# Key weights ahead of query weights, and later loads and statistics for three quarters of x

**Profiler page.** One profiled execution on the slowest core, in us unless ns is written; L12 is line 12 of the kernel. 1 busy time (PEld: TensorE's weight loads), 2 busy tenths in 40 slices (PEclk: granted clock), 3 DMA queues, 4 the chain that ended last, 5 costly groups with the idle time before them and its releaser, 6 DMA issues. The chain is left out here.

```text
span 1072.4 us, 25493 instructions
## 1 busy us (share of the span) xinstructions
PE 969.7 (90%) x7822; PEld 778.6 (73%) x7822; DVE 866.7 (81%) x3530; ACT 673.0 (63%) x1053; POOL 550.2 (51%) x484
## 2 busy tenths in 40 slices
PE   5589898988898888989889888899999999999998
PEld 4467677777676776777777765588888888888886
DVE  4789998889898998988889977777777777777775
ACT  3046464465464554645546545588888888888886
POOL 2148766667476675765666755733334433333340
PEclk9989998999999999999999998999999999999999
DMA  9523423425234243342342520000000000000000
GB/s 275 129 62 83 101 62 86 96 61 118 63 85 96 61 109 72 77 103 62 81 100 63 118 63 3 1 11 11 11 10 10 10 10 10 20 10 10 10 11 20
DMA packets 36755, 64.08 MB, mean 60 GB/s; under 512 B 7780, under 2 KB 22148, under 8 KB 36676
## 3 DMA queue, kind: packets, MB, share of 16 engines
q1 hardware_dynamic: 33460, 62.17, 24.7%
q10 hardware_dynamic: 3216, 1.07, 0.4%
HBM read 7.64 MB, written 4.19 MB: 11 GB/s over the span
## 5 line engine op out<-in xcount | busy, mean ns | idle before, releaser
L564 DVE CUSTOM_DVE_ANT_0 scores_q<-scores_q,mask 128x128 f32<-128x128 f32 x1008 | 323.3, 392 | 3.6 <-PE scores_q L877 2.6
L665 DVE TENSOR_TENSOR Qstack<-probs,Qstack 128x512 fp32r<-128x512 f32 x256 | 178.9, 700 | 88.9 <-ACT probs L504 87.5
L445 ACT ACTIVATE probs<-scores_k 128x1536 f32<-128x1536 f32 x126 | 183.2, 1454 | 71.5 <-PE scores_k L892 70.6
L972 PE MATMUL bank<-Qstack 128*128 128x512 f32 x768 | 217.5, 391 | 3.2 <-DVE Qstack L665 2.9
L320 POOL TENSOR_SCALAR_AFFINE_SELECT probs<-probs 128x512 f32<-128x512 f32 x256 | 176.3, 713 | 60.1 <-ACT probs L445 59.5
L972 PEld LDWEIGHTS bank<-Qstack 128*128 128x128 f32 x768 | 142.7, 188 | 37.6 <-issue 4.9
L502 ACT ACTIVATE Qstack<-scores_q,b_col 128x512 fp32r<-128x512 f32 x192 | 132.5, 690 | 39.9 <-PE scores_q L965 25.1
L435 ACT ACTIVATE O<-bank 128x256 f32<-128x256 f32 x128 | 45.9, 383 | 172.1 <-PE bank L906 168.8
L564 DVE DVE_READ_ACCUMULATOR2_ANT qmax<- 128x1 f32 x1024 | 141.9, 139 | 0.7
L329 POOL TENSOR_TENSOR probs<-probs 128x512 f32<-128x512 f32 x96 | 132.3, 1392 | 2.7
L504 ACT ACTIVATE probs<-scores_q,b_col 128x512 f32<-128x512 f32 x192 | 130.8, 681 | 0.0
(11 more groups left out here) (161 smaller groups left out, 1812.3 us busy)
## 6 DMA issues: line engine op xcount, KB each, us to landing
Qstack<-q_hi SPq DMA_DIRECT2D x256, 128.0 KB, 2.4
Qstack<-q_lo SPq DMA_DIRECT2D x128, 128.0 KB, 2.3
out<-probs SPq DMA_DIRECT2D x16, 256.0 KB, 2.3
w_raw<-in_L_ffn_w SPq DMA_DIRECT2D x1, 1024.0 KB, 10.7
X<-in_L_attn_x_bld SPq DMA_DIRECT2D x1, 768.0 KB, 6.9
probs<-in_L_attn_Wq SPq DMA_DIRECT2D x1, 512.0 KB, 4.6
probs<-in_L_attn_Wout SPq DMA_DIRECT2D x1, 512.0 KB, 8.3
Qstack<-m_hi ACTq DMA_DIRECT2D x32, 16.0 KB, 2.1
```

The lines of the kernel that those rows point to most:

```text
L445: act.activation(Pr[(NG * u + t) % PR][:, 0:PG], bank[:, :, :].rearrange("p a q -> p (a q)"), ACT.Exp).then_inc(exp_done, 1)
L564: ins = dve.tensor_tensor_reduce(part, part, late, 1.0, MASKED, ALU.add, ALU.max, qmax[:, G * t + j, min(a_, 1):min(a_, 1) + 1])
L665: dve.tensor_tensor(h_lo[k % NH], hid[k % NH], h_hi[k % NH].bitcast(F32), ALU.subtract).then_inc(hlo_done, 1)
L972: ins = pe.matmul(sum_banks[u][:, :], ws[:, k, :], hs[k % NH], start=(k == 0 and m == 0), stop=(k == HC - 1 and m == 2))
```

**Starting point.**

| what | value |
|---|---|
| time, median of 3 runs | 1073.17 us (1071.52 to 1073.99) |
| span of the profiled execution | 1072.4 us |
| TensorE busy | 969.7 us, 90% |
| VectorE busy | 866.7 us, 81% |
| ScalarE busy | 673.0 us, 63% |
| GpSimd busy | 550.2 us, 51% |

**Computes.**

```python
def attention(x):                       # x is layer-normed
    q = einsum('bld,dhk->blhk', x, Wq)              # 16 heads of 64
    latent = einsum('bld,dc->blc', x, Wkv_down)     # 32 wide
    k = einsum('blc,chk->blhk', latent, Wk_up)
    v = einsum('blc,chk->blhk', latent, Wv_up)
    attn = softmax(where(causal, q @ k / sqrt(64), min))
    return einsum('bqhd,hdo->bqo', attn @ v, Wout)
def experts(x):                         # x is layer-normed, 8 experts
    gates = softmax(rmsnorm(x @ gate_w.T + gate_b) / 0.5)
    g, idx = top_k(gates, 1)
    norm_g = g / (g + 1e-6)
    y = sum over hidden units of all experts: gelu(x @ w1 + b1) @ w2 + b2
    return (y * norm_g).sum(experts)
x = x + attention(layernorm(x))
x = x + experts(layernorm(x))
```

**Patch.** The loads of Wk_up and Wv_up are issued ahead of Wq, and TensorE transposes them first; ScalarE copies Wq's transposes after the first copies of x. The loads of tiles 16 to 31, 32 to 47 and 48 to 63 are issued behind the query stacks of batch 1, 2 and 3, and the expert weights behind those of batch 4. The statistics of tiles 4 to 15 come after the low part of batch 0's queries. Those of tiles 16 to 63, in pieces of eight, come at two places in each of the steps 0, 1 and 2, with the power on GpSimd at the end of the same step. The maxima of batch 0's first head group come ahead of the low part of batch 1's queries.

```diff
--- before.py
+++ after.py
@@ -107,7 +107,7 @@
         wq_in, wk_in, wo_in, lat_in, ffn_in = sem("wq_in"), sem("wk_in"), sem("wo_in"), sem("lat_in"), sem("ffn_in")
         consts, zeroed = sem("consts"), sem("zeroed")
         masks_set, ones_set, selects_begun, shuffles_begun = sem("masks_set"), sem("ones_set"), sem("selects_begun"), sem("shuffles_begun")
-        k_zeroed, wT_ready, wT_copied, v_copied = sem("k_zeroed"), sem("wT_ready"), sem("wT_copied"), sem("v_copied")
+        k_zeroed, kvT_ready, qT_ready, wT_copied, v_copied = sem("k_zeroed"), sem("kvT_ready"), sem("qT_ready"), sem("wT_copied"), sem("v_copied")
         A_ready, A_copied, vo_ready, vo_copied = sem("A_ready"), sem("A_copied"), sem("vo_ready"), sem("vo_copied")
         var_ready, rstd_done = sem("var_ready"), sem("rstd_done")
         maxima_begun = sem("maxima_begun")
@@ -233,21 +233,24 @@
         with nc.Block() as block:
             @block.sync
             def _(sp):
+                def load_x(n):
+                    sp.dma_start(X[:, SQ * n:SQ * n + SQ, :], x_tiles[:, SQ * n:SQ * n + SQ, :]).then_inc(x_in[n + 1], 16)
+
                 sp.dma_start(X[:, 0:FIRST, :], x_tiles[:, 0:FIRST, :]).then_inc(x_in[0], 16)
-                sp.dma_start(wq_sb, Wq.rearrange("d h k -> d (h k)")).then_inc(wq_in, 16)
                 sp.dma_start(wk_sb, Wk_up.rearrange("c h k -> c (h k)")).then_inc(wk_in, 16)
                 sp.dma_start(wv_sb, Wv_up.rearrange("c h k -> c (h k)")).then_inc(wk_in, 16)
+                sp.dma_start(wq_sb, Wq.rearrange("d h k -> d (h k)")).then_inc(wq_in, 16)
                 sp.dma_start(X[:, FIRST:SQ, :], x_tiles[:, FIRST:SQ, :]).then_inc(x_in[1], 16)
                 sp.dma_start(wo_sb, Wout.rearrange("(g a) k o -> (a k) g o", a=2)).then_inc(wo_in, 16)
-                for n in range(1, 4):
-                    sp.dma_start(X[:, SQ * n:SQ * n + SQ, :], x_tiles[:, SQ * n:SQ * n + SQ, :]).then_inc(x_in[n + 1], 16)
-                sp.dma_start(w1_raw[:, :, :], w1.rearrange("e d f -> d e f")).then_inc(ffn_in, 16)
-                sp.dma_start(w2_raw[:, :, :], w2.rearrange("e (a p) d -> p (e a) d", p=P)).then_inc(ffn_in, 16)
-                sp.dma_start(gw[:, :], gate_w).then_inc(gw_in, 16)
-                sp.dma_start(gate_rows[:, 0, :], gate_b.rearrange("(o e) -> o e", o=1)).then_inc(gw_in, 16)
-                sp.dma_start(gate_rows[:, 1, :], rms_w.rearrange("(o e) -> o e", o=1)).then_inc(gw_in, 16)
-                sp.dma_start(b2_rows[:, :], b2).then_inc(b2_in, 16)
-                sp.dma_start(b1_rows[:, :], b1.rearrange("e (a p) -> (e a) p", p=P)).then_inc(b1_in, 16)
+
+                def load_ffn():
+                    sp.dma_start(w1_raw[:, :, :], w1.rearrange("e d f -> d e f")).then_inc(ffn_in, 16)
+                    sp.dma_start(w2_raw[:, :, :], w2.rearrange("e (a p) d -> p (e a) d", p=P)).then_inc(ffn_in, 16)
+                    sp.dma_start(gw[:, :], gate_w).then_inc(gw_in, 16)
+                    sp.dma_start(gate_rows[:, 0, :], gate_b.rearrange("(o e) -> o e", o=1)).then_inc(gw_in, 16)
+                    sp.dma_start(gate_rows[:, 1, :], rms_w.rearrange("(o e) -> o e", o=1)).then_inc(gw_in, 16)
+                    sp.dma_start(b2_rows[:, :], b2).then_inc(b2_in, 16)
+                    sp.dma_start(b1_rows[:, :], b1.rearrange("e (a p) -> (e a) p", p=P)).then_inc(b1_in, 16)
 
                 def stack_q(b, r, u):
 
@@ -260,10 +263,15 @@
 
                 stack_q(0, 0, 0)
                 stack_q(1, 0, 1)
+                load_x(1)
 
                 def step(i, r, u, ahead):
                     if ahead >= 2:
                         stack_q(i + 2, *turn(r, u, 2))
+                    if not later(i, 2):
+                        load_x(i + 2)
+                    elif not later(i, 3):
+                        load_ffn()
                 batches(sp, step)
 
 
@@ -309,7 +317,6 @@
                 low_xT(0)
                 root(FIRST, SQ - FIRST, 2)
                 low_xT(1)
-                root(SQ, SQ, 4)
 
                 def mask_probs(b, t, u):
                     pool.wait_ge(exp_done, NG * b + t + 1)
@@ -361,8 +368,8 @@
                     sum_probs(i, 1, u)
                     sum_probs(i, 2, u)
                     mask_probs(i, 3, u)
-                    if isinstance(i, int) and i in (1, 2):
-                        root(SQ * (i + 1), SQ, 4 * i + 3)
+                    if not later(i, 3):
+                        root(SQ * (i + 1), SQ, 2 * i + 4)
                 batches(pool, step)
                 divide(B - 1)
 
@@ -378,15 +385,17 @@
             @block.scalar
             def _(act):
                 act.dma_start(wlat[:, :], Wkv).then_inc(lat_in, 16)
-                act.wait_ge(wT_ready, 1)
+                act.wait_ge(kvT_ready, 1)
                 act.wait_ge(k_zeroed, 1)
-                act.wait_ge(zeroed, 7)
-                act.activation(wqT, SB_[:, 0:2, :].rearrange("p a (g d) -> p (a g) d", d=D), ACT.Copy).then_inc(wT_copied, 1)
                 for s in range(2):
                     half = slice(HD * s, HD * s + HD)
                     act.activation(wkT[half, :, s, :], SB_[half, 2, 0:H // 2 * C].rearrange("p (g c) -> p g c", c=C),
                                    ACT.Copy).then_inc(wT_copied, 1)
                 act.activation(wvT, SB_[:, 2, H // 2 * C:H * C].rearrange("p (g c) -> p g c", c=C), ACT.Copy).then_inc(v_copied, 1)
+
+                def copy_wq():
+                    act.wait_ge(qT_ready, 1)
+                    act.activation(wqT, SB_[:, 0:2, :].rearrange("p a (g d) -> p (a g) d", d=D), ACT.Copy).then_inc(wT_copied, 1)
 
                 def copy_A():
                     act.wait_ge(A_ready, 1)
@@ -445,6 +454,7 @@
                     act.activation(Pr[(NG * u + t) % PR][:, 0:PG], bank[:, :, :].rearrange("p a q -> p (a q)"), ACT.Exp).then_inc(exp_done, 1)
 
                 copy_xT(0)
+                copy_wq()
                 high_latents(0, 0)
                 copy_A()
                 high_queries(0, None)
@@ -708,27 +718,23 @@
                 normalize(0)
                 normalize(1)
                 low_latents(0, 0)
-                token_stats(1, 1, FIRST, SQ - FIRST)
                 dve.wait_ge(A_copied, 1)
                 dve.tensor_tensor(A_lo[:, :, :].rearrange("p h c -> p (h c)"), A_full,
                                   A_hi[:, :, :].rearrange("p h c -> p (h c)").bitcast(F32), ALU.subtract).then_inc(A_lo_done, 1)
                 low_queries(0)
-                token_stats(2, 2, SQ, SQ // 2)
+                token_stats(1, 1, FIRST, SQ - FIRST)
                 low_latents(1, 1)
-                token_stats(3, 2, SQ + SQ // 2, SQ // 2)
-                token_stats(4, 3, 2 * SQ, SQ // 2)
+                dve.wait_ge(consts, 3)
+                maxima(0, 0)
                 low_queries(1)
                 dve.wait_ge(rstd_done, 2)
                 normalize(2)
-                dve.wait_ge(consts, 3)
-                for t in range(NG):
+                for t in range(1, NG):
                     maxima(0, t)
                 split_max(0, 0, 0)
 
-                def late_stats(p):
-
-                    first = 2 * SQ + SQ // 2 + SQ // 4 * p
-                    token_stats(5 + p, 1 + first // SQ, first, SQ // 4)
+                def late_stats(n, half):
+                    token_stats(2 * n + half, 1 + n, SQ * n + SQ // 2 * half, SQ // 2)
 
                 def step(i, r, u, ahead):
                     if later(i, 1):
@@ -738,9 +744,8 @@
                             maxima(i + 1, t)
                         if t == 0 and later(i, 1):
                             spread_sums(i - 1)
-                        if t == 0 and not later(i, 1):
-                            for p in range(3):
-                                late_stats(p)
+                        if t == 2 and not later(i, 3):
+                            late_stats(i + 1, 0)
                         if t == 0 and ahead >= 2:
                             low_latents(i + 2, (u + 2) % NBUF)
                         if t == 2 and ahead >= 2:
@@ -767,7 +772,7 @@
                             dve.wait_ge(rstd_done, 5)
                         normalize(i + 3)
                     if not later(i, 3):
-                        late_stats(3 + i)
+                        late_stats(i + 1, 1)
                 batches(dve, step)
                 invert_sums(B - 1)
                 spread_sums(B - 1)
@@ -804,15 +809,18 @@
             def _(pe):
 
                 pe.wait_ge(consts, 1)
-                pe.wait_ge(wq_in, 16)
-                for g in range(H // 2):
-                    pe.transpose(SB_[:, g // 4, g % 4 * D:g % 4 * D + D], wq_sb[:, g * P:g * P + P], ident[:, :])
                 pe.wait_ge(wk_in, 32)
                 for v, w in enumerate((wk_sb, wv_sb)):
                     for g in range(H // 2):
                         at = (v * H // 2 + g) * C
                         ins = pe.transpose(SB_[:, 2, at:at + C], w[:, g * P:g * P + P], ident[0:C, 0:C])
```

(9 more changed lines are left out.)

**Effect.** Run time went up by 1.2%.

| | before | changed |
|---|---|---|
| median, us | 1073.58 (4 runs, 1071.52 to 1078.86) | 1087.39 (4 runs, 1083.99 to 1090.61) |
| span of the profiled execution, us | 1072.4 | 1088.9 (its own time 1090.61) |
| mean granted TensorE clock in it | 0.981 | 0.959 |

The ratio is 1.0121 with a 95% interval from 1.0088 to 1.0155: the changed kernel is 1.2% slower, about 13 us. Where these 13 us lie is best read from one marker that occurs once per batch, the GpSimd subtraction that writes xT_lo for batch i + 2 at the head of step i. Before, the markers that open steps 0 to 4 stand at 55.19, 79.45, 98.38, 117.48 and 136.42 us. In the profile after they stand at 49.65, 76.72, 101.21, 125.84 and 149.77. So the start won 5.5 us, and steps 0 to 3 lost 2.8, 5.6, 5.5 and 5.0.

The account below looks back on a forecast made before the run. The expert part's TensorE chain was taken to set the end, so only its begin could move. Terms 4.1 + 2.0 - 5.6 - 0.3 gave 0.2 us faster; with some work hidden, 1.2 us faster: 1072.0 us, range 1067.5 to 1077.5.

Parts of the forecast that it names:

- The expert chain keeps its place and only its begin moves: Expert part: its TensorE chain sets the kernel's end, so the change can only move when that chain begins.
- The start wins 4.1 us: Prologue: earlier query stacks and maxima bring the second group of maxima to 38.9 us in place of 43.0.
- Step 0 wins 2 us: Step 0: three small statistics pieces in its middle become one large, 2 us won, as VectorE rarely waits there.
- Steps 1 and 2 lose 2.8 us each: Steps 1 and 2: two large pieces replace one small, 3.4 us more on VectorE; about 2.8 of each shows, 5.6 lost.
- Part of the added work hides in VectorE's wait for the sums: Steps: some added statistics may fit in VectorE's wait, so 1.2 us faster was taken in place of 0.2.
- The loads cost 0 to 1 us: Steps: 1 MB loads run beside the stacks of the maxima, for which TensorE waits already; 0 to 1 us allowed.
- The case against the forecast: Steps: each of three loads delays the stacked maxima by 1 to 2 us, statistics show fully; about 1077 us.

**Why the prediction was wrong.**

The main cause of the loss is that the statistics of 24 tiles (16 to 39) left the start, where VectorE had time, for steps 1 and 2, which VectorE already filled: each of the two now has 16 tiles in place of four. (Tiles 40 to 63 had their statistics in steps 0 to 2 before, too.) With all loads ahead of the query stacks and the new start, the kernel took 1072.56 us with the statistics at their old places and 1084.01 with them at the new ones: 11.5 of the 13.8 us between the medians. What the late loads cost, less the earlier start that they allow, is the 3.4 us from 1084.01 to 1087.39; the intervals of these two overlap.

In the traces, steps 0 to 3 lost 18.9 us in all: 11.1 by the statistics, 7.1 by the late loads and 0.7 by the new start, if the three are put in one after the other in the order new start, statistics, late loads. In another order the shares could differ. The late loads with the statistics at their old places were not run; with one of the two pieces of each step left out and the loads late, steps 0 to 3 still took 92.8 us, against 81.2 before.

- The expert chain keeps its place and only its begin moves: right. The last batch marker moved by 16.7 us and the span by 16.5.
- The start wins 4.1 us: right, and a little more. Step 0 opened 5.5 us earlier, and the second group of maxima began at 37.51 us in place of 43.00. With the later loads and the statistics put back and only the new start kept, step 0 opened 2.8 us earlier and 1.3 us were left in the time (1072.56 against 1073.88 us), within the noise: there the query stacks again stand behind the loads.
- Step 0 wins 2 us, because three small pieces become one large: wrong, it lost 2.8 us. Two things failed. The small piece at the end of step 0 also became a large one, which the sum left out; VectorE's work in the step fell by 0.8 us (20.76 to 19.96) and not by 2. And the pieces were counted and not placed: the old ones stood behind the first group of maxima, the new one stands ahead of the last, and TensorE waited 5.7 us there in place of 2.6; with the piece moved to the end of the step, step 0 took 24.8 us in place of 27.1. Set beside each other, the runs put 1.1 of the 2.8 us to the statistics, 1.0 to the late loads and 0.7 to the new start. The granted clock of 0.68 over the step, in place of 0.86, isn't mainly the work of the statistics: it had fallen in the start already, at 36 us, and with the statistics at their old places it was 0.70.
- Steps 1 and 2 lose 2.8 us each: the mechanism was right, the size half. They lost 5.6 and 5.5. This is the largest term that was mis-sized. The piece in the middle of the step costs 3.4 us and not 2.4, as its addition waits for a GpSimd operation (1.13 us in place of 0.17); with the 1.0 us more of the piece at the end about 4.5 us are added to each step (VectorE's busy time rose by 4.1 and 4.6), against 0.5 us that were free. And TensorE's clock was left out: in step 1 the transposition came 3.1 us later, and the sums and weighted sums behind it took 5.58 us in place of 3.17, at a clock of 0.50 for most of it. Another place in the step did not help where the loads stood first: 24 us a step with the piece in the middle, 24.3 and 25.3 with it at the end. Beside the late loads the same move won 6.0 us (1081.37 in place of 1087.39), for a reason that isn't shown.
- Part of the added work hides in VectorE's wait for the sums: wrong. VectorE was busy 18.41 of 18.93 us in step 1, so there was half a microsecond to hide in.
- The loads cost 0 to 1 us: wrong in the trace, where they cost 7.1: 1.0 in step 0, 0.6 in each of steps 1 and 2, and 5.0 in step 3, which has no statistics. There the stacks of the maxima landed after 6.6 and 7.5 us beside 2 MB of expert weights; with these weights loaded first the step took 18.93 us. In the medians this is 2.8 us and not certain, as the intervals overlap. The case against the forecast, loads and statistics in full, was put at 1077 us; both cost more than it allowed.

The Trainium skill ("TensorE: Matmul & The Clock Gate", HAM oscillation — how this bites in real kernels) tells of a kernel in which a DMA wait in each turn throws the clock back and the matmuls behind it run cold. The trace shows the same in steps 1 and 2, behind a wait for VectorE (4.3 us in step 1, and the granted clock at 0.50 behind it). It would also account for what shortening the statistics by a microsecond gave, 0.4 us a step: the wait fell from 4.3 and 4.8 to 3.7 us and the clock still fell. In step 3 of that same run, behind a wait of 1.5 us in place of 2.7, the clock stayed at 1.00 and the step took 19.94 us in place of 23.93.

What stays open: how much of the loss the clock alone carries. Extra matmuls in the wait kept it up in step 0, but the stacks of the maxima became the next wait in the later steps. The 3.3 us that the profiled execution lost behind step 3 lie mainly in four steps, 6, 9, 15 and 18, each of which follows a head of VectorE's loop: they took 19.67, 20.94, 19.52 and 20.94 us at a granted clock of 0.91, 0.84, 0.91 and 0.84. Before, step 6 was like that (20.51 us at 0.84). Why the clock falls in some of these steps and not in others is open; the run with the loads first and the same statistics had none.

**What to carry to other kernels.**

Before moving work into a steady stage, divide that engine's busy time by the length of one turn: at 97%, 4.1 to 4.6 us of added work made the turn 5 to 5.6 us longer, and neither of the two places tried avoided it, while the same work in a start with idle time cost nothing that the median shows. Add to it what the wait does to TensorE behind it; here a wait of 4.3 us was followed by matmuls that took 2.4 us longer. And let large loads end before a small, urgent transfer is issued: a 16 KB stack took 7.5 us in place of 2.2.

**What the hardware showed unexpectedly.**

- A VectorE tensor_scalar of 128x8 took 0.17 us alone and 1.13 us while GpSimd ran a tensor_tensor of about 1.25 us, and the two ended together (88.43 and 88.41 us); bn_stats and bn_aggr beside such operations were not stretched (1.64 and 0.64 us). The Trainium skill ("GPSIMD Engine Reference", Specifications) says that GpSimd shares its interfaces to the on-chip memory with VectorE, and that it contends with VectorE instructions in a 2-port mode or with two inputs from there. These rows agree in that one small instruction waits for the end of a longer one; that this tensor_scalar ran in such a mode, no run here shows.
- Leaving 48 bn_stats and bn_aggr out of the code ahead of a loop went with a change in the loop itself: instruction packets between 160 and 600 us fell from 37 to 3, and every third step from 20.2 to 19.0 us, as VectorE no longer stood 2.8 to 3 us at the loop's head. The kernel before and the runs that kept the instructions have the 37 packets. An experiment that removes instructions can so gain about 8 us (seven turns of 1.2 us) that have nothing to do with the work removed.
- The granted clock of the start varied between similar programs: it stayed at 1.00 until 68 us in the kernel before, fell at 36 us in the changed one, and at about 23 us with only the new start; steps 1 to 3 of the last took the same time as before (18.92, 19.10 and 18.93 us).
